# Perceiver layer on one core: exponential read straight from the score banks by ACT, its bounds applied afterwards in SBUF by DVE

## The chip, the cores and the metric

The kernel runs on one core of one Trainium2 chip. The metric is the device time of one execution in microseconds. TensorE is called PE here, VectorE DVE, ScalarE ACT, GpSimd POOL and SyncE SP.

## What is computed

One layer over 32 batches of 64 latents with 128 features: cross-attention of the latents to 128 context rows, causal linear attention with an exact-gelu feed-forward, and a mixture of eight experts. The change touches the softmax of the cross-attention only:

```python
attn = jnp.einsum('bhnd,bhsd->bhns', q, k) * scale      # scale = 64 ** -0.5
attn = jnp.clip(attn, -11.0, 11.0)
attn = jax.nn.softmax(attn, axis=-1)
out = jnp.einsum('bhns,bhsd->bhnd', attn, v)
```

The softmax is computed without subtracting a maximum: the kernel makes exp(clip(s)), multiplies it by the values with a column of ones behind them, and divides by what that column gives.

## The kernel before

The work is cut into 16 groups of two batches (128 latent rows). Five strands of work are in flight at once, one group apart each, and a step `s` runs all five: XF (cross-attention up to scores and values) for group s, XB (probabilities times values, output projection) for s-1, LF (front of the linear attention) for s-2, LB (its back) for s-3, and F (feed-forward and the logits of the expert gate) for s-4. There are 20 steps; steps 4 to 14 are a hardware loop, the others are unrolled. Each engine has its own list of work in a step, written out by hand in its function `step`, and runs it strictly in that order; engines meet through semaphores only. After the steps come the routing of rows to experts and the expert tiles, which the change leaves alone.

PSUM has eight banks, each counted by two semaphores: `bank_filled[n]` (PE has written) and `bank_drained[n]` (the last reader is done). XF owns banks 0 and 1 and takes them in turn: lat 0, ctx 1, t 0 to 3 on 0 1 0 1, then S00 on 0, V00 on 1, V01 on 0, S01 on 1, S10 on 0, V10 on 1, S11 on 0, V11 on 1. (Sbc are the scores of batch b of the group, heads 8c to 8c+7; Vbc its values.) XB has one bank, 2, for heads 0 to 3, then T0, T1 and the projection. PE may write a bank only when its previous contents are drained, and it waits in place: everything after the waiting work in its list waits too.

What the lists say around the change:

- PE: ..., XB heads 3, LB turn 0, **S00**, LB turn 1, V00, LF values 0, **XB turn 0** (`turn`, L462 to L467; it needs heads 3 divided, since all of XB shares bank 2), LB projection (L473), V01, XB turn 1, **S01**, feed-forward down (L541), LF scores (L504), XB projection, **S10**, V10, LF values 1, **r_inputs** (the transpose of `z_r`, L413, a wait for DVE), **S11**, V11, r_gate (L549, which needs `zr_t` from DVE), then LB heads of the next step.
- ACT: ..., LB turned 0 and 1 (`ot_l`), **x_exp 00**, copy V00, copy LF values 0, XB turned 0 (`ot_x`), f_gelu (a table load, four gelus, a table load back, L728 to L732), XB turned 1, copy V01, **x_exp 01**, **x_exp 10**, copy V10, copy LF values 1, **x_exp 11**, copy V11.
- DVE: ..., l_phi 3, **x_clip 00**, divide heads 3 of XB (L907, L908, `o_x`), in_stats, l_finish, **x_clip 01**, l_mask 0 (`a_t`, L895), l_normalise, f_finish, x_finish, r_normalise (`z_r`, the second L836), **x_clip 10**, l_mask 1, x_normalise, r_turned (`zr_t`, L964), in_normalise, **x_clip 11**, r_logits.

Before the change a score bank is drained by DVE: `x_clip` reads it, clips to +-88 (11 divided by the scale) into one of two SBUF buffers `clipped`, and counts up `bank_drained`; `x_exp` on ACT waits for that count, reads `clipped`, writes `probs` and counts `probs_ready`, for which `x_pv` on PE waits before its first product.

Of the kernel before, what the change touches and what calls it, by code (L numbers as in the profile page):

```python
# [3 lines left out]

NB, NL, D = 32, 64, 128
NC = 128
# [4 lines left out]
P = 128  # L11
NG = NB // 2
BG = NB // NG
# [9 lines left out]
SCALE = DH ** -0.5  # L23
CLIP = 11.0
# [32 lines left out]
def perceiver_layer(nc, x, ctx, wts, out, slots):  # L57
# [8 lines left out]
    ALU = mybir.AluOpType  # L66
    ACT = mybir.ActivationFunctionType
# [8 lines left out]
    XF = Banks(0, 2, ["lat", "ctx"] + [("t", k) for k in range(4)]  # L76
               + [("S", 0, 0), ("V", 0, 0), ("V", 0, 1), ("S", 0, 1), ("S", 1, 0), ("V", 1, 0),
                  ("S", 1, 1), ("V", 1, 1)], 2)
    XB = Banks(2, 1, [("heads", q) for q in range(4)] + [("T", 0), ("T", 1), "out"], 2)
# [8 lines left out]
    with es:  # L88
        def sb(name, shape, dt=F32):
            return es.enter_context(nc.sbuf_tensor(name, shape, dt))  # L90

        def sem(name):
            return es.enter_context(nc.semaphore(name))
# [25 lines left out]
        ctx_t = sb("ctx_t", [P, BG * NC])  # L119
        ctx_hi, ctx_lo = (sb(f"ctx_{part}", [P, BG * NC], F32R) for part in ("hi", "lo"))  # L120
        t_hi, t_lo = (sb(f"t_{part}", [P, H, P], F32R) for part in ("hi", "lo"))
        clipped = sb("clipped", [P, 2, 512])
        probs = sb("probs", [P, BG, H * NL])
        v_x = sb("v_x", [P, BG, H, DH + 1])
        o_x = sb("o_x", [P, INNER])
# [92 lines left out]
        bank_filled = [sem(f"bank_filled{n}") for n in range(8)]  # L218
# [23 lines left out]
        probs_ready = sem("probs_ready")  # L242
# [406 lines left out]
        def _(act):  # L649
# [28 lines left out]
            def taken(stage, name, g):  # L678
                act.wait_ge(bank_drained[stage.bank(name)], stage.count(name, g) + 1)
# [27 lines left out]
                copy_out(stage, ("T", c), g, ot[:, c * 512:(c + 1) * 512])  # L707

            def x_exp(g, b, c):
                n = 2 * b + c  # L710
                taken(XF, ("S", b, c), g)
                nc.scalar.activation(probs[:, b, c * 512:(c + 1) * 512], clipped[:, n % 2, :], ACT.Exp,  # L712
                                     scale=SCALE).then_inc(probs_ready, 1)

            def l_exp(g, k):

# [18 lines left out]
            def step(xf, xb, lf, lb, f, gi):  # L735
                on(xf, x_context)
                for k in range(4):
                    on(xf, x_t, k)
                    on(lf, l_exp, k)
                on(lb, turned, LB, ot_l, 0)  # L740
                on(lb, turned, LB, ot_l, 1)
                on(xf, x_exp, 0, 0)
                on(xf, x_values, 0, 0)
                on(lf, l_values, 0)
                on(xb, turned, XB, ot_x, 0)
                on(f, f_gelu)
                on(xb, turned, XB, ot_x, 1)
                on(xf, x_values, 0, 1)
                on(xf, x_exp, 0, 1)
                on(xf, x_exp, 1, 0)  # L750
                on(xf, x_values, 1, 0)
                on(lf, l_values, 1)
                on(xf, x_exp, 1, 1)
                on(xf, x_values, 1, 1)
# [35 lines left out]
        def _(dve):  # L790
            V = nc.vector
# [26 lines left out]
            def filled(stage, name, g):  # L818
                bank = stage.bank(name)
                dve.wait_ge(bank_filled[bank], stage.count(name, g) + 1)  # L820
                return ps[bank], bank_drained[bank]

            def taken(stage, name, g):

                dve.wait_ge(bank_drained[stage.bank(name)], stage.count(name, g) + 1)
# [57 lines left out]
                                       op0=ALU.max, op1=ALU.add).then_inc(drained, 1)  # L883

            def x_clip(g, b, c):
                n = 2 * b + c
                if n >= 2:
                    dve.wait_ge(probs_ready, g * (2 * BG) + (n - 1))
                bank, drained = filled(XF, ("S", b, c), g)
                V.tensor_scalar(clipped[:, n % 2, :], bank[:], -CLIP / SCALE, CLIP / SCALE,  # L890
                                ALU.max, ALU.min).then_inc(drained, 1)

            def l_mask(g, par):
                bank, drained = filled(LF, ("A", par), g)
# [75 lines left out]
            def step(xf, xb, lf, lb, f, gi):  # L970
# [16 lines left out]
                on(xf, x_t_low, 3)  # L987
                on(lf, l_phi, 3)
                on(xf, x_clip, 0, 0)
                on(xb, divide_heads, XB, 3, o_x, of_x)  # L990
                on(gi, in_stats)
                on(lb, l_finish)
                on(xf, x_clip, 0, 1)
                on(lf, l_mask, 0)
                on(lb, l_normalise)
                on(f, f_finish)
                on(xb, x_finish)
                on(f, r_normalise)
                on(xf, x_clip, 1, 0)
                on(lf, l_mask, 1)  # L1000
                on(xb, x_normalise)
# [55 lines left out]
            bank, drained = filled(R, "rank", 0)  # L1057
            totals = bank[:, NT * NE:2 * NT * NE].rearrange("p (t e) -> p t e", e=NE)
            now(V.tensor_copy(w[0], totals))
            a, b, reach = w[0], w[1], 1  # L1060
            while reach < NT:
                V.tensor_copy(b[:, 0:reach, :], a[:, 0:reach, :])  # L1062
                now(V.tensor_tensor(b[:, reach:, :], a[:, reach:, :], a[:, 0:NT - reach, :], ALU.add))  # L1063
                a, b, reach = b, (w[2] if b is w[1] else w[1]), 2 * reach
# [230 lines left out]
```

## Time and profile before

| what | value |
|---|---|
| median of 3 runs | 672.28 us (669.47 to 673.09) |
| the profiled execution, own time | 672.04 us |
| its span, first to last instruction | 670.2 us |
| PE busy | 563.2 us, 84% |
| DVE busy | 399.9 us, 60% |
| ACT busy | 349.2 us, 52% |
| POOL busy | 124.9 us, 19% |
| mean granted clock of PE | 0.934 |
| one step of the hardware loop | 31.06 us (r_inputs at 308.88 and again at 339.94) |

The span is shorter than the execution's own time by 1.8 us, which lies around it. A timeline row gives the start from the span's beginning, the duration in us, the engine, the line in kernel.py, the operation, what it writes and reads, and in brackets how long the engine sat idle before it and who ended the wait. Consecutive rows of a pipelined engine can overlap: what counts for the sum is the distance from start to start.

### The profile page before, as it was taken

To read this page: it belongs to the slowest core of one execution; us is meant where nothing else is said; L and a number is where in the kernel's file an instruction comes from. 1 tells how busy PE (TensorE), PEld (TensorE's weight loads), DVE (VectorE), ACT (ScalarE), POOL (GpSimd) and SP (SyncE) were. 2 spreads that over 40 slices of the span, in tenths; PEclk is the share of its full clock that TensorE was granted. 3 is DMA by queue.
4 is the path that set the end of the run, shared out by engine and by line. 5 is a ranking of instruction groups with operands and counts; after the bars stand their busy time and mean duration, and the time that the engine had idled before them with its cause. 6 is when DMAs were issued, how large, how long until landed. Compare 5 with 4: busy or idle time off the path is not lost. (4 is left out here: it accounts for less than half of the span.)

```text
span 670.2 us, 18056 instructions
## 1 busy us (share of the span) xinstructions
PE 563.2 (84%) x6270; PEld 492.8 (74%) x6271; DVE 399.9 (60%) x1300; ACT 349.2 (52%) x642; POOL 124.9 (19%) x210
## 2 busy tenths in 40 slices
PE   0868899999999999999999999999998865205995
PEld 0856779897887979797979788797977754205995
DVE  0355667767586767667576767676665542502664
ACT  0235546575666666575747566666656323102552
POOL 4010111202112021212020211202020000072444
PEclk9979999999999999999999999999999677556999
DMA  8600000000000000000000000096000000023330
GB/s 223 181 0 10 9 10 2 9 2 8 0 8 0 8 8 0 8 0 8 0 8 0 8 0 8 0 241 205 2 2 1 1 2 0 0 94 99 90 84 13
DMA packets 25920, 22.69 MB, mean 34 GB/s; under 512 B 4038, under 2 KB 22001, under 8 KB 25888
## 3 DMA queue, kind: packets, MB, share of 16 engines
q1 hardware_dynamic: 22352, 18.43, 9.8%
q0 software_dynamic: 1808, 3.82, 2.0%
q8 instruction: 20, 0.33, 0.2%
q10 hardware_dynamic: 1728, 0.01, 0.1%
q14 instruction: 12, 0.10, 0.0%
HBM read 15.94 MB, written 6.84 MB: 34 GB/s over the span
## 5 line engine op out<-in xcount | busy, mean ns | idle before, releaser
L712 ACT ACTIVATE probs<-clipped 128x512 f32<-128x512 f32 x64 | 40.3, 630 | 86.7 <-DVE clipped L890 86.6
L433 PE MATMUL bank<-lat_t,attn_weights 128*128 128x128 f32 x512 | 73.8, 289 | 0.4 <-DVE t_lo L874 0.3
L485 PE MATMUL bank<-h_t,attn_weights 128*128 128x128 f32 x512 | 69.6, 281 | 0.6 <-DVE h_t L868 0.6
L433 PEld LDWEIGHTS bank<-lat_t,attn_weights 128*128 128x128 f32 x512 | 63.8, 196 | 4.0 <-DVE t_lo L874 0.5
L485 PEld LDWEIGHTS bank<-h_t,attn_weights 128*128 128x128 f32 x512 | 63.8, 196 | 1.4 <-issue 1.0
L881 DVE SCALAR_TENSOR_TENSOR qk_t<-bank,phi_exp 128x512 f32<-128x512 f32 x64 | 44.3, 692 | 31.4 <-ACT phi_exp L722 31.0
L890 DVE TENSOR_SCALAR clipped<-bank 128x512 f32<-128x512 f32 x64 | 44.0, 687 | 20.5 <-PE bank L421 20.4
L718 ACT ACTIVATE neg_relu<-bank 128x512 f32<-128x512 f32 x64 | 38.2, 598 | 30.8 <-PE bank L485 30.8
L694 ACT ACTIVATE t_hi<-bank 128x512 fp32r<-128x512 f32 x64 | 38.2, 596 | 30.5 <-PE bank L433 30.5
L874 DVE TENSOR_TENSOR t_lo<-bank,t_hi 128x512 fp32r<-128x512 f32 x64 | 44.1, 689 | 16.7 <-ACT t_hi L694 14.5
L1186 POOL TENSOR_TENSOR rstd_in<-var_in,minus_half 128x3 f32<-128x3 f32 x16 | 13.8, 864 | 190.0 <-DVE var_in L830 181.9
L457 PE MATMUL bank<-v_x,probs 128*64 128x65 f32 x1024 | 43.9, 227 | 3.4 <-ACT v_x L683 2.0
L457 PEld LDWEIGHTS bank<-v_x,probs 128*64 128x64 f32 x1024 | 35.2, 137 | 13.0 <-issue 6.2
L522 PE MATMUL bank<-v_l,a_t 64*64 64x65 f32 x1024 | 40.2, 232 | 1.4 <-DVE o_l L908 1.3
L722 ACT ACTIVATE phi_exp<-neg_relu 128x512 f32<-128x512 f32 x64 | 40.3, 630 | 2.0
L522 PEld LDWEIGHTS bank<-v_l,a_t 64*64 64x64 f32 x1024 | 35.9, 145 | 4.9 <-issue 2.6
L683 ACT ACTIVATE v_x<-bank 128x512 f32<-128x512 f32 x64 | 37.5, 586 | 0.0
L895 DVE TENSOR_TENSOR a_t<-bank,causal 128x512 f32<-128x512 f32 x32 | 22.0, 686 | 21.5 <-PE bank L504 21.5
L772 ACT ACTIVATE o_x<-e_w 128x512 f32 x24 | 15.0, 630 | 37.1 <-PE bank L606 20.3
L683 ACT ACTIVATE ot_l<-bank 128x512 f32<-128x512 f32 x32 | 18.9, 598 | 29.6 <-PE bank L466 29.5
L606 PE MATMUL bank<-ident,o_l 128*128 128x128 f32 x24 | 7.3, 306 | 31.7 <-DMA o_l<-slots_dram 30.1
L419 PE MATMUL bank<-t_hi,ctx_lo 128*128 128x512 f32 x64 | 30.9, 483 | 3.2 <-DVE clipped L890 3.1
(187 smaller groups left out, 1291.4 us busy)
## 6 DMA issues: line engine op xcount, KB each, us to landing
slots_dram<-empty_record SPq DMA_DIRECT2D x1, 3084.0 KB, 15.8
ctx_in<-in_ctx_dram SPq DMA_DIRECT2D x16, 128.0 KB, 2.1
e_w<-in_L_ffn_w_dram SPq DMA_DIRECT2D x1, 2048.0 KB, 21.4
attn_weights<-slots_dram SPq DMA_DIRECT2D x24, 64.5 KB, 2.0
o_l<-slots_dram SPq DMA_DIRECT2D x24, 64.0 KB, 1.8
state<-in_x_dram SPq DMA_DIRECT2D x1, 960.0 KB, 9.6
e_w<-in_L_xattn_Wq_dram SPq DMA_DIRECT2D x1, 512.0 KB
e_w<-in_L_xattn_Wkv_dram SPq DMA_DIRECT2D x1, 512.0 KB
```

The costliest lines, as they stand in the source:

```text
L433: last = mm(bank[:, m * P:(m + 1) * P], absorbed[:, 4 * k + m, :], lat_t[:], start=True, stop=True)
L457: last = mm(bank[b * NL:(b + 1) * NL, m * (DH + 1):(m + 1) * (DH + 1)], probs[:, b, h * NL:(h + 1) * NL], v_x[:, b, h, :], start=True, sto ...
L485: last = mm(bank[:, m * P:(m + 1) * P], w[:, c * P:(c + 1) * P], h_t[:], start=True, stop=True)
L522: last[n] = mm(banks[n][0][rows, m * (DH + 1):(m + 1) * (DH + 1)], a_t[rows, h % 2, h // 2, :], v_l[rows, h, :], start=True, stop=True)
L683: nc.scalar.activation(dst, src(bank), ACT.Copy).then_inc(drained, 1)
L694: nc.scalar.activation(t_hi[:, 4 * k:4 * k + 4, :], bank[:].rearrange("p (m t) -> p m t", m=4), ACT.Copy).then_inc(t_hi_ready, 1)
L712: nc.scalar.activation(probs[:, b, c * 512:(c + 1) * 512], clipped[:, n % 2, :], ACT.Exp, scale=SCALE).then_inc(probs_ready, 1)
L718: nc.scalar.activation(neg_relu[:, k % 2, :], bank[:], ACT.Relu, scale=-1.0).then_inc(relu_ready, 1)
L722: nc.scalar.activation(phi_exp[:, k % 2, :], neg_relu[:, k % 2, :], ACT.Exp, scale=-1.0).then_inc(phi_exp_ready, 1)
L874: V.tensor_tensor(t_lo[:, 4 * k:4 * k + 4, :], bank[:].rearrange("p (m t) -> p m t", m=4), t_hi[:, 4 * k:4 * k + 4, :].bitcast(F32), ALU.s ...
L881: V.scalar_tensor_tensor(out=qk_t[:, 4 * k:4 * k + 4, :].rearrange("p a b -> p (a b)"), in0=bank[:], scalar=0.0, in1=phi_exp[:, k % 2, :], ...
L890: V.tensor_scalar(clipped[:, n % 2, :], bank[:], -CLIP / SCALE, CLIP / SCALE, ALU.max, ALU.min).then_inc(drained, 1)
```

## The change

ACT's `x_exp` now waits for the score bank itself, reads it, writes `probs` and drains the bank. DVE's `x_clip` waits for the bank to be drained, then bounds the exponentials in place in `probs` between e^-11 and e^11, and counts `probs_ready`. The buffers `clipped` and DVE's wait for a free one are gone; ACT gets a wait, before the first exponential of a group, for the products that still read the previous group's `probs` (bank 2, heads 3). No list of work is reordered, and PE's and POOL's code is unchanged.

```diff
-        clipped = sb("clipped", [P, 2, 512])
...
             def x_exp(g, b, c):
-                n = 2 * b + c
-                taken(XF, ("S", b, c), g)
-                nc.scalar.activation(probs[:, b, c * 512:(c + 1) * 512], clipped[:, n % 2, :], ACT.Exp,
-                                     scale=SCALE).then_inc(probs_ready, 1)
+
+                if (b, c) == (0, 0) and not (isinstance(g, int) and g == 0):
+                    act.wait_ge(bank_filled[XB.bank(("heads", 3))], XB.count(("heads", 3), g - 1) + 1)
+                bank, drained = filled(XF, ("S", b, c), g)
+                nc.scalar.activation(probs[:, b, c * 512:(c + 1) * 512], bank[:], ACT.Exp,
+                                     scale=SCALE).then_inc(drained, 1)
...
             def x_clip(g, b, c):
-                n = 2 * b + c
-                if n >= 2:
-                    dve.wait_ge(probs_ready, g * (2 * BG) + (n - 1))
-                bank, drained = filled(XF, ("S", b, c), g)
-                V.tensor_scalar(clipped[:, n % 2, :], bank[:], -CLIP / SCALE, CLIP / SCALE,
-                                ALU.max, ALU.min).then_inc(drained, 1)
+                taken(XF, ("S", b, c), g)
+                part = probs[:, b, c * 512:(c + 1) * 512]
+                V.tensor_scalar(part, part, exp(-CLIP), exp(CLIP), ALU.max, ALU.min).then_inc(probs_ready, 1)
```

On DVE, in the hardware loop, from the last l_phi of a step to the division of heads 3 (`qk_t` is l_phi's output, `rden_x` and `o_x` the division's; `bank_filled0` and `bank_drained0` are the two counts of S00's bank). Before:

```order
L881 SCALAR_TENSOR_TENSOR qk_t<-bank,phi_exp 128x512 [waits phi_exp_ready,bank_filled3]
L820 REGISTER_ALU
L890 TENSOR_SCALAR clipped<-bank 128x512 [waits bank_filled0]
L820 REGISTER_ALU
L907 RECIPROCAL rden_x<-bank 128x4 [waits bank_filled2]
L813 REGISTER_ALU
L908 TENSOR_TENSOR o_x<-bank,rden_x 128x256 [waits x_step]
```

and now:

```order
L883 SCALAR_TENSOR_TENSOR qk_t<-bank,phi_exp 128x512 [waits phi_exp_ready,bank_filled3]
L827 REGISTER_ALU
L890 TENSOR_SCALAR probs<-probs 128x512 [waits bank_drained0]
L822 REGISTER_ALU
L906 RECIPROCAL rden_x<-bank 128x4 [waits bank_filled2]
L815 REGISTER_ALU
L907 TENSOR_TENSOR o_x<-bank,rden_x 128x256 [waits x_step]
```

The clip keeps its place ahead of the division, but waits for ACT's exponential in place of PE's scores.

On ACT, in the hardware loop, from LB's second turned tile to XB's first. Before:

```order
L683 ACTIVATE ot_l<-bank 128x512 [waits bank_filled6]
L679 REGISTER_ALU
L712 ACTIVATE probs<-clipped 128x512 [waits bank_drained0]
L683 ACTIVATE v_x<-bank 128x8x64 [waits bank_filled1]
L675 REGISTER_ALU
L683 ACTIVATE v_l<-bank 128x8x64 [waits bank_filled4]
L675 ISA
L683 ACTIVATE ot_x<-bank 128x512 [waits bank_filled2]
```

and now:

```order
L683 ACTIVATE ot_l<-bank 128x512 [waits bank_filled6]
L712 ISA
L675 REGISTER_ALU [waits bank_filled2]
L714 ACTIVATE probs<-bank 128x512 [waits bank_filled0]
L683 ACTIVATE v_x<-bank 128x8x64 [waits bank_filled1]
L675 REGISTER_ALU
L683 ACTIVATE v_l<-bank 128x8x64 [waits bank_filled4]
L675 REGISTER_ALU
L683 ACTIVATE ot_x<-bank 128x512 [waits bank_filled2]
```

The exponential stays behind `ot_l` and now reads the bank; one wait on bank 2 stands ahead of it.

## Rows read from the trace of the kernel before

**Rows 1.** The page, busy time, share of the span and instructions of PE.

```profile
PE 563.2 (84%) x6270; PEld 492.8 (74%) x6271; DVE 399.9 (60%) x1300; ACT 349.2 (52%) x642; POOL 124.9 (19%) x210
```

**Rows 2.** Timeline of PE in one step of the hardware loop.

```profile
328.86 0.60 PE L466 MATMUL bank<-ident,o_x 128*128 128x128 f32 x4
...
336.82 0.48 PE L419 MATMUL bank<-t_hi,ctx_lo 128*128 128x512 f32 x1
...
337.60 0.39 PE L419 MATMUL bank<-wv_hi,ctx_lo 128*128 128x512 f32 x1
...
338.76 0.39 PE L421 MATMUL bank<-wv_hi,h_hi 128*128 128x512 f32 x1
339.94 0.30 PE L413 MATMUL bank<-ident,z_r 128*128 128x128 f32 x1 [0.78 <-DVE z_r L836]
340.44 0.50 PE L419 MATMUL bank<-t_hi,ctx_lo 128*128 128x512 f32 x1 [0.21 <-DVE clipped L890]
...
341.59 0.50 PE L419 MATMUL bank<-wv_hi,ctx_lo 128*128 128x512 f32 x1 [0.17 <-ACT v_x L683]
...
342.40 0.28 PE L549 MATMUL bank<-gate_b_t,zr_t 128*128 128x8 f32 x2
```

**Rows 3.** Timeline of DVE over the same step.

```profile
309.25 0.68 DVE L895 TENSOR_TENSOR a_t<-bank,causal 128x512 f32<-128x512 f32 x1
...
310.35 0.29 DVE L964 COPY zr_t<-bank 128x128 f32<-128x128 f32 x1
...
327.23 0.69 DVE L890 TENSOR_SCALAR clipped<-bank 128x512 f32<-128x512 f32 x1 [0.74 <-PE bank L421]
327.83 0.17 DVE L907 RECIPROCAL rden_x<-bank 128x4 f32<-128x4 f32 x1
328.04 0.42 DVE L908 TENSOR_TENSOR o_x<-bank,rden_x 128x256 f32<-128x256 f32 x1
...
335.18 0.69 DVE L895 TENSOR_TENSOR a_t<-bank,causal 128x512 f32<-128x512 f32 x1 [1.35 <-PE bank L504]
...
339.45 0.34 DVE L836 TENSOR_SCALAR z_r<-records,mv_r,rstd_r 128x128 f32 x1
```

**Rows 4.** Timeline of ACT over the same step.

```profile
327.66 0.60 ACT L683 ACTIVATE ot_l<-bank 128x512 f32<-128x512 f32 x1 [0.53 <-PE bank L466]
328.16 0.63 ACT L712 ACTIVATE probs<-clipped 128x512 f32<-128x512 f32 x1
...
329.63 0.61 ACT L683 ACTIVATE ot_x<-bank 128x512 f32<-128x512 f32 x1
...
335.29 0.63 ACT L712 ACTIVATE probs<-clipped 128x512 f32<-128x512 f32 x1
```

**Rows 5.** DVE's groups by line and shape: count | busy us, mean ns | idle.

```profile
L836 DVE TENSOR_SCALAR z_in<-ctx_in,mv_in,rstd_in 128x128 f32<-128x128 f32 x32 | 9.6, 342 | 0.0
...
L868 DVE TENSOR_SCALAR lat_t<-bank,cols 128x128 f32<-128x128 f32 x16 | 6.6, 410 | 14.8 <-PE bank L413 14.8
...
L1029 DVE CAST wv_hi<-probs 128x2048 fp32r<-128x2048 f32 x1 | 1.2, 1227 | 0.0
```

**Rows 6.** Timelines of PE and ACT in steps 0 and 1, before the linear attention fills in.

```profile
54.12 0.69 PE L457 MATMUL bank<-v_x,probs 128*64 128x65 f32 x16 [0.93 <-ACT v_x L683]
...
63.67 0.66 PE L466 MATMUL bank<-ident,o_x 128*128 128x128 f32 x4 [0.64 <-DVE o_x L908]
...
74.09 0.69 PE L457 MATMUL bank<-v_x,probs 128*64 128x65 f32 x16 [0.83 <-ACT v_x L683]
...
64.36 0.60 ACT L683 ACTIVATE ot_x<-bank 128x512 f32<-128x512 f32 x1
```

**Rows 7.** PE in step 16; window behind it: PE, PEld, DVE, ACT, POOL busy, clock.

```profile
520.33 0.30 PE L413 MATMUL bank<-ident,z_r 128*128 128x128 f32 x1 [1.77 <-DVE z_r L836]
521.54 0.59 PE L549 MATMUL bank<-gate_b_t,zr_t 128*128 128x8 f32 x2 [0.92 <-DVE zr_t L964]
...
520.76:531.00 10.24, 8.86 (x85) 7.99 (x85) 4.23 (x15) 2.45 (x4) 0.75 (x2) 0.50 0.01 2
```

More of the change, by code:

```diff
@@ L3 @@
 from contextlib import ExitStack
+from math import exp
 NB, NL, D = 32, 64, 128
```

## The prediction

> **What bounds the kernel now.** I read the page first, then PE's waits, then the timelines of one loop step engine by engine. The page has PE busy for 84% of the span [rows 1], and DVE and ACT for much less, so the shares say only that PE is the candidate. PE's timeline of a step says where it is not busy: in a 31.06 us step of the hardware loop it sits idle three times, all near the step's end. It waits 0.78 us for `z_r` from DVE before r_inputs, then 0.21 us for DVE's clip to drain the bank that S11 wants, then 0.17 us for ACT's copy of V10 before V11 [rows 2]. The pattern stands in steps 4 to 15, twelve times. So the loop is bound by PE's work plus one chain through DVE that ends at `z_r`; a change in ACT or DVE is worth what it does to these waits, and to waits that have no length yet because their data come just in time.
>
> Two such places matter. XB's turn 0 starts on PE at 328.86 without a wait [rows 2], but needs heads 3 divided; DVE finishes that at 328.46 (328.04 + 0.42), directly behind clip 00 [rows 3]. That is 0.4 us of slack. And l_mask 0 on DVE starts at 335.18, when PE's LF scores come; it had waited 1.35 us, since clip 01 was long done [rows 3]. From l_mask 0 DVE goes in its fixed order to `z_r` (start 339.45), and PE goes on at 339.94.
>
> ACT is the third party. From `ot_l` at 327.66 it works without a pause: exponential 00 at 328.16, `ot_x` at 329.63, the gelu with its two table loads, exponential 01 at 335.29 [rows 4]. Today nobody but the probabilities, far later, waits for these exponentials. After the change DVE does.
>
> **The change, part by part.** The durations are those of one execution, whose own time is 672.04 us, 0.24 under the median; the sum is made against 672.04.
>
> *The exponential.* It reads PSUM in place of SBUF: 0.60 us as the copies out of a bank take, at most the 0.63 it takes now [rows 4]. I take 0.60. The 0.03 us are worth nothing. The extra wait on bank 2 is for products that stand ahead of S00 in PE's list, so it is met; it costs sequencer time behind a running `ot_l`, zero.
>
> *The clip.* No row has this operation from SBUF to SBUF at 128x512. Above, it is bounded by 0.69, what it takes from a bank [rows 3]. Below, by 0.31, a quarter of the 1227 ns of the 2048-element cast in SBUF [rows 5]. Between the two I go by the nearest pair, one operation in both memories: TENSOR_SCALAR over 128 elements takes 410 ns from a bank and 342 ns in SBUF [rows 5]; 68 ns less per 128 elements is 0.27 less for 512, so 0.42 us. The next DVE instruction starts 0.09 before a clip ends today (327.83 against 327.92), so I put it 0.34 behind the new clip's start.
>
> By the Trainium skill, page "VectorE: DVE Perf Modes", the perf-mode tier table gives a 32-bit tensor_scalar two elements per cycle in SBUF and one with any PSUM operand. Its section on the TRN2 errata has 58 + 512/2 cycles at 0.96 GHz for such an instruction, an estimate of 0.33 us, by which the sum below would be some 3 us lower; its hint that SBUF sources pay a fixed extra latency is not seen in the pair of rows above.
>
> *Place one, XB's turn 0.* Exponential 00 ends at 328.76. DVE's clip 00, which started at 327.23, now starts at about 328.81. The reciprocal follows 0.34 behind, the division 0.21 behind that and takes 0.42, so heads 3 are divided at 329.78. PE goes on 0.06 later (in step 1 it waited for just this work [rows 6]), at 329.84 in place of 328.86: **1.0 us late**. There was 0.4 of slack; the change uses 1.4.
>
> *Place two, z_r.* PE's turn 0 feeds ACT's `ot_x`, which starts 0.69 behind a turn that had waited (63.67 to 64.36 [rows 6]): 330.53, against 329.63 now. ACT then works through to exponential 01 in 5.66 us as before (329.63 to 335.29): it starts at 336.19 and ends at 336.79. Clip 01 starts at 336.84 and l_mask 0 at 337.18, **2.0 us late**. What comes behind it on DVE is in fixed order and was not waiting for PE, so `z_r` and with it r_inputs on PE are 2.0 late: 341.94. PE itself is only 1.0 late there, its last LF matmul ends at 338.76 + 0.39 + 1.0 = 340.15. So the wait for `z_r` grows from 0.78 to **1.8 us**.
>
> *What comes back.* S10 is now drained by ACT, V10 copied right behind it, neither behind DVE's normalisations: both are done before 340.15. The waits of S11 and V11 go. S11 gets 0.25 back (its 0.21, and the restart). V10 follows S10 by 0.78 where nothing waits (336.82 to 337.60), V11 follows S11 by 1.15 [rows 2]: 0.37 back. V11's first matmul takes 0.50 in place of 0.39: 0.1 back. Together 0.72. r_gate then comes at 343.68; `zr_t` must be there. From `z_r`'s end at 341.79 DVE has clip 10 (0.42), then l_mask 1, behind whose start `zr_t` starts after 1.10 and takes 0.29 [rows 3]: 343.60. It just fits; it is what is late next. The last clip, 11, has PE's LB heads and three transposes in front of the first product that needs it.
>
> *The sum.* A step of the twelve costs 2.0 - 0.72 = 1.28, together 15.4 us. Steps 0 and 1 gain: PE waited there 0.93 and 0.83 us for V11's copy, which sat behind an exponential that sat behind a clip [rows 6]; both waits go, 1.8 us. Step 2 is even (division later by 0.4, V11 and the first product earlier). Step 3 has no gelu; it pays 1.0 at turn 0 and gets 0.3 back at V11: +0.7. Steps 16 to 19 have no softmax. 672.04 + 15.4 - 1.8 + 0.6 = **686.2 us**, 2.1% slower.
>
> **The rivals.**
>
> *The clock falls.* In step 16 PE was idle for 1.77 us before r_inputs and, after one 0.30 us transpose, for another 0.92; the granted clock went to 0.50 (1.2 GHz) from 520.76 to 531.00 [rows 7]. The new 1.8 us wait is as long as that one. Against: work follows it at once. For: it comes in eleven loop steps, and if it is some tenths longer nothing separates it from that case. One fall costs about 5 us (10.24 us at half clock, during which PE was busy for 8.86). With three, 701 us; with one, 691.
>
> *The clip is no faster in SBUF*, 0.69: 0.27 on turn 0, 0.27 more on `z_r`, and clip 10 makes `zr_t` late, so that r_gate waits for it. A step costs 1.9, in all 694 us, and the wait for `z_r` passes 2.1 us, so that clock falls come on top. Against it speak rows 5.
>
> *Faster.* Both engines have less to do (DVE by 64 times 0.27 us), and PE's waits for clips go. If DVE does not become late at the two places, the twelve steps gain 0.72 each and steps 0 and 1 their 1.8: 672.0 - 8.6 - 1.8 = 661.6 us. What decides is whether exponential 00 ends before 327.8, 1.1 us (clip, reciprocal, division) ahead of turn 0: in the rows it starts only at 328.16, because `ot_l` stands ahead of it on ACT [rows 4]. By the page named above and its ScalarE row (172 against 224 cycles fixed for a PSUM source) the exchange is a gain on both engines, which tells nothing of the order.
>
> *About even.* The delays are half of mine and what comes back pays for them, z_r late by 0.7: 672 us. Nothing in the rows hides them. That the change doesn't do what it says is excluded: the order of instructions shows the exponential reading the bank and the clip waiting for it.
>
> **How the numbers follow.** The forecast (clock holds in all or nearly all steps) gets 0.52; the clock rival 0.28; the slow clip 0.08; about even 0.06; faster 0.06. The sum's own error is some tenths of a us in each of twelve steps, 679 to 692. To hold eight in ten the range must reach three falls: 679 to 702. A measurement of this kernel can tell about 0.5%, 3.4 us, from no change. Slower by more: 0.88; within: 0.06; faster: 0.06.
>
> **What would show it.** PE's timeline: a wait of about 0.9 us before XB's turn 0, ended by DVE's `o_x`, new in every loop step; a wait for `z_r` of about 1.8; no wait before S11 and V11; a step of 32.3 us. DVE: clips of 0.42 us that wait for ACT, with an idle time of about 2.3 us before clip 00 in place of 0.74 [rows 3]. ACT: exponentials of 0.60 that wait for PE or for nothing. Clock: 1.00 up to step 15. Wrong it is if turn 0 has no wait, if clips take 0.69, or if the clock falls inside the loop.

## The result, and the profile after the change

The changed kernel takes 693.57 us (median of 4 runs, 688.84 to 697.19) against 671.03 for the kernel before on the same chip: a ratio of 1.0342, 95% interval 1.0302 to 1.0382, or 22.5 us more. The profiled execution took 693.99 us, its span 692.2.

Groups of the two operations that changed (busy us, mean ns, then idle time before them and its releaser). Before:

```profile
L712 ACT ACTIVATE probs<-clipped 128x512 f32<-128x512 f32 x64 | 40.3, 630 | 86.7 <-DVE clipped L890 86.6
...
L890 DVE TENSOR_SCALAR clipped<-bank 128x512 f32<-128x512 f32 x64 | 44.0, 687 | 20.5 <-PE bank L421 20.4
```

and now, with the busy times of the page above them:

```profile
PE 567.4 (82%) x6270; PEld 499.3 (72%) x6271; DVE 382.1 (55%) x1300; ACT 354.2 (51%) x642; POOL 125.7 (18%) x210
...
L714 ACT ACTIVATE probs<-bank 128x512 f32<-128x512 f32 x64 | 38.3, 598 | 63.7 <-PE bank L421 63.4
...
L890 DVE TENSOR_SCALAR probs<-probs 128x512 f32<-128x512 f32 x64 | 27.1, 424 | 77.6 <-ACT probs L714 77.5
```

DVE has 17.8 us less to do and the kernel is slower by 22.5: the work was never the point. The exponential takes 598 ns in place of 630, the clip 424 ns in place of 687, and the clip now waits for ACT 77.5 us in all. Those waits are the change's price on DVE, and what matters is who stands behind them. ACT sits idle for 63.7 us before the exponentials, of which PE's scores end 63.4: the added wait on bank 2 costs nothing that can be seen.

Timeline of PE in one loop step of the changed kernel. To compare it with [rows 2 to 4]: ACT's second `ot_l`, ahead of all that the change moves, starts at 304.52 here and at 327.66 there, so 23.14 us are to be added.

```profile
306.67 0.66 PE L466 MATMUL bank<-ident,o_x 128*128 128x128 f32 x4 [0.79 <-DVE o_x L907]
...
316.61 0.39 PE L421 MATMUL bank<-wv_hi,h_hi 128*128 128x512 f32 x1
318.77 0.30 PE L413 MATMUL bank<-ident,z_r 128*128 128x128 f32 x1 [1.76 <-DVE z_r L838]
318.98 0.47 PE L419 MATMUL bank<-t_hi,ctx_lo 128*128 128x512 f32 x1
...
319.75 0.39 PE L419 MATMUL bank<-wv_hi,ctx_lo 128*128 128x512 f32 x1
...
320.45 0.28 PE L549 MATMUL bank<-gate_b_t,zr_t 128*128 128x8 f32 x2
321.19 1.15 PE L522 MATMUL bank<-v_l,a_t 64*64 64x65 f32 x32 [0.46 <-issue]
```

XB's turn 0 waits 0.79 us for DVE's `o_x`, where it did not wait; the wait for `z_r` is 1.76 us in place of 0.78; S11 and V11 follow without one. And there is one new idle time, 0.46 us ahead of LB's heads (L522), labelled issue: PE waited there for nothing that the profile shows. DVE and ACT over the same step:

```profile
305.64 0.43 DVE L890 TENSOR_SCALAR probs<-probs 128x512 f32<-128x512 f32 x1 [2.29 <-ACT probs L714]
305.98 0.18 DVE L906 RECIPROCAL rden_x<-bank 128x4 f32<-128x4 f32 x1
306.19 0.42 DVE L907 TENSOR_TENSOR o_x<-bank,rden_x 128x256 f32<-128x256 f32 x1
...
313.65 0.43 DVE L890 TENSOR_SCALAR probs<-probs 128x512 f32<-128x512 f32 x1 [3.13 <-ACT probs L714]
313.99 0.69 DVE L894 TENSOR_TENSOR a_t<-bank,causal 128x512 f32<-128x512 f32 x1
...
318.28 0.34 DVE L838 TENSOR_SCALAR z_r<-records,mv_r,rstd_r 128x128 f32 x1
```

```profile
304.52 0.60 ACT L683 ACTIVATE ot_l<-bank 128x512 f32<-128x512 f32 x1 [0.53 <-PE bank L466]
305.01 0.59 ACT L714 ACTIVATE probs<-bank 128x512 f32<-128x512 f32 x1
...
307.36 0.60 ACT L683 ACTIVATE ot_x<-bank 128x512 f32<-128x512 f32 x1 [0.78 <-PE bank L466]
...
313.01 0.60 ACT L714 ACTIVATE probs<-bank 128x512 f32<-128x512 f32 x1
```

The chain can be read straight down: exponential 00 ends at 305.60, clip 00 starts at 305.64, the division ends at 306.61, PE's turn goes at 306.67, ACT's `ot_x` at 307.36, then the gelu, exponential 01 ends at 313.61, clip 01 starts at 313.65, l_mask 0 at 313.99 where it no longer waits for PE, `z_r` at 318.28.

A loop step in which the clock holds takes 32.6 us (r_inputs at 153.74 and at 186.37, for one) against 31.06. But the clock does not hold in all. The granted clock over the twelve steps, and in two of the stretches where it was at its lower level, 1.2 GHz (columns: us, then PE, PEld, DVE, ACT, POOL busy, then the clock):

```profile
150.00:480.00 330.00, 301.92 (x3540) 266.00 (x3542) 203.14 (x687) 198.43 (x348) 49.75 (x90) 0.97 0.09 23
286.50:289.90 3.40, 3.31 (x39) 2.90 (x38) 1.31 (x6) 1.00 (x2) 0.00 (x0) 0.50 0.13 39
385.50:392.30 6.80, 6.58 (x65) 5.94 (x64) 3.81 (x15) 1.85 (x4) 0.24 (x1) 0.50 0.07 19
```

Six times in the loop it fell, each time 0.4 to 1.5 us behind the start of r_inputs. Five falls last 3.4 us, of which four make their step 33.5 to 33.7 us (the fifth is in the loop's last step, which takes 33.1); one lasts 6.8 and makes its step 35.2. So each fall starts behind the wait for `z_r` and ahead of the issue time, which comes 2.0 to 2.5 us behind r_inputs. In the step whose r_inputs is at 186.37 the clock fell at 187.49, and no idle time is left before LB's heads:

```profile
187.66 0.63 PE L420 MATMUL bank<-wv_lo,ctx_hi 128*128 128x512 f32 x1
...
188.87 2.00 PE L522 MATMUL bank<-v_l,a_t 64*64 64x65 f32 x32
```

In the steps with a fall the issue time is 0.2 us or less, in the other five of the loop 0.41 to 0.50.

### The profile page after: what moved, and what is told of

Its sections match the earlier page's. It is cut to its first block and busy times, and to the rows that moved or that the text cites. A ratio compares the mean times of both kernels' runs of the same rounds, so it can differ in the third digit from the quotient of the medians.

```text
span 692.2 us, 18061 instructions
## 1 busy us (share of the span) xinstructions
PE 567.4 (82%) x6270; PEld 499.3 (72%) x6271; DVE 382.1 (55%) x1300; ACT 354.2 (51%) x642; POOL 125.7 (18%) x210
## 5 line engine op out<-in xcount | busy, mean ns | idle before, releaser
L714 ACT ACTIVATE probs<-bank 128x512 f32<-128x512 f32 x64 | 38.3, 598 | 63.7 <-PE bank L421 63.4
L890 DVE TENSOR_SCALAR probs<-probs 128x512 f32<-128x512 f32 x64 | 27.1, 424 | 77.6 <-ACT probs L714 77.5
L433 PEld LDWEIGHTS bank<-lat_t,attn_weights 128*128 128x128 f32 x512 | 65.2, 200 | 3.5 <-DVE lat_t L870 0.5
L522 PE MATMUL bank<-v_l,a_t 64*64 64x65 f32 x1024 | 43.8, 245 | 4.0 <-issue 2.5
L522 PEld LDWEIGHTS bank<-v_l,a_t 64*64 64x64 f32 x1024 | 39.3, 157 | 7.5 <-issue 5.5
L688 ACT ACTIVATE ctx_t<-bank,cols 128x256 f32<-128x256 f32 x16 | 9.0, 565 | 47.5 <-PE bank L413 47.5
L473 PE MATMUL bank<-attn_weights,ot_x 128*128 128x128 f32 x256 | 32.8, 281 | 0.0
```

The lines of the kernel that those rows point to most:

```text
L433: last = mm(bank[:, m * P:(m + 1) * P], absorbed[:, 4 * k + m, :], lat_t[:], start=True, stop=True)
L473: last = mm(bank[:, 0:D], ot[:, c * P:(c + 1) * P], wo[:, c, :], start=(c == 0), stop=(c == 7))
L522: last[n] = mm(banks[n][0][rows, m * (DH + 1):(m + 1) * (DH + 1)], a_t[rows, h % 2, h // 2, :], v_l[rows, h, :], start=True, stop=True)
L714: nc.scalar.activation(probs[:, b, c * 512:(c + 1) * 512], bank[:], ACT.Exp, scale=SCALE).then_inc(drained, 1)
```

## The experiments

All are timed against the kernel before on the same chip; its median was 669.24 us on the chip of e1 to e4, 671.19 on that of e5 to e8, and 669.18 on that of e9 to e11, while the expectations of e1 to e4 were worked out from the 672.04 us of the prediction. "As changed" means the rest is the changed kernel. The first four ask where the time is lost, the others what the new idle time does. What was to be told apart: the two-place theory of the prediction (DVE stands behind ACT ahead of heads 3's division and ahead of l_mask 0), `z_r` alone, or a cost of reading the bank on ACT.

### e1_old00 and e2_old01: one exponential by the old route

```diff
+        clipped = sb("clipped", [P, 2, 512])
...
             def x_exp(g, b, c):
...
+                if (b, c) in ((0, 0),):          # e2_old01: ((0, 1),)
+                    act.wait_ge(bank_drained[XF.bank(("S", b, c))], XF.count(("S", b, c), g) + 1)
+                    nc.scalar.activation(probs[:, b, c * 512:(c + 1) * 512], clipped[:, c, :], ACT.Exp,
+                                         scale=SCALE).then_inc(probs_ready, 1)
+                    return
...
             def x_clip(g, b, c):
+                if (b, c) in ((0, 0),):          # e2_old01: ((0, 1),)
+                    bank, drained = filled(XF, ("S", b, c), g)
+                    V.tensor_scalar(clipped[:, c, :], bank[:], -CLIP / SCALE, CLIP / SCALE,
+                                    ALU.max, ALU.min).then_inc(drained, 1)
+                    return
```

> The first exponential of a group (00) goes by the old route again (clip from the bank by DVE, exponential from SBUF by ACT), the other three by the new one. Two-place theory: turn 0 of XB is on time again, exponential 01 ends at 335.9 on the step's scale in place of 336.8, so z_r is 1.1 us late, PE's wait for it is 1.8 to 1.9 us and the clock falls go on as in the changed kernel. A step without a fall 31.06 + 1.1 - 0.72 + 0.26 = 31.7 us; 678 to 685 us in all. Rival 'z_r alone' (the wait before turn 0 is absorbed later anyway): no gain over the changed kernel, 690 to 694. Rival 'reading the bank costs' (ACT in the bank slows PE, by the exponential): three quarters of the 22.5 us, 688.

> Exponential 01 alone goes by the old route. Two-place theory: PE waits 0.8 us before turn 0 as in the changed kernel, but l_mask 0 is no longer behind ACT, so the wait for z_r is back at 0.8 us, and with it the clock holds at 1.00 through the loop. A step 31.06 + 0.9 - 0.72 + 0.26 = 31.5; 675 to 678 us. Rival 'z_r alone': about 665, faster than before. Rival 'reading the bank costs': 688.

e1_old00: 680.35 us, ratio 1.0142 (1.0087 to 1.0197). e2_old01: 673.0 us, ratio 1.0048 (1.0030 to 1.0067). Timeline of PE, a step of e1_old00:

```profile
247.70 0.30 PE L414 MATMUL bank<-ident,z_r 128*128 128x128 f32 x1 [1.88 <-DVE z_r L844]
250.17 1.15 PE L523 MATMUL bank<-v_l,a_t 64*64 64x65 f32 x32 [0.49 <-issue]
```

and of e2_old01:

```profile
236.43 0.66 PE L467 MATMUL bank<-ident,o_x 128*128 128x128 f32 x4 [0.81 <-DVE o_x L918]
247.56 0.30 PE L414 MATMUL bank<-ident,z_r 128*128 128x128 f32 x1 [0.80 <-DVE z_r L844]
```

With 00 by the old route the wait before turn 0 is gone and the one for `z_r` stays, 1.88 us; a step without a fall takes 31.75 us and the clock falls six times in the loop. With 01 by the old route it is the other way round: turn 0 waits 0.81, `z_r` 0.80, every loop step takes 31.68 us and the clock is 1.00 throughout. Each place costs its own share, and neither rival fits: `z_r` alone would have made e2 faster than before, a cost by the exponential would have put both at 688. (e2 is 2 us under its expectation; the kernel before is 3 us lower on this chip.)

### e3_old0001: both by the old route

The same edit with ((0, 0), (0, 1)).

> Exponentials 00 and 01 by the old route, 10 and 11 by the new one. Two-place theory: both waits are gone, z_r's wait is 0.8 us, the waits before S11 and V11 stay away: step 30.6 us, 663 to 666 us, faster than the kernel before by about 1%. Rival 'reading the bank costs': half of the 22.5 us, 682.

659.98 us, ratio 0.9850 (0.9825 to 0.9874). In a step PE waits only for `z_r`, and for the issue time:

```profile
241.36 0.30 PE L414 MATMUL bank<-ident,z_r 128*128 128x128 f32 x1 [0.80 <-DVE z_r L844]
243.83 1.15 PE L523 MATMUL bank<-v_l,a_t 64*64 64x65 f32 x32 [0.50 <-issue]
```

The step is 30.67 us. So the second half of the change (S10 and S11 drained by ACT) is a gain of 0.4 us in each step, and more in the first steps. The time is 3 us below the expectation, as the kernel before is on this chip.

### e4_late: all four by the new route, DVE's list reordered

```diff
                 on(lf, l_phi, 3)
-                on(xf, x_clip, 0, 0)
                 on(xb, divide_heads, XB, 3, o_x, of_x)
                 on(gi, in_stats)
+                on(xf, x_clip, 0, 0)
                 on(lb, l_finish)
-                on(xf, x_clip, 0, 1)
...
                 on(f, r_normalise)
-                on(xf, x_clip, 1, 0)
+                on(xf, x_clip, 0, 1)
                 on(lf, l_mask, 1)
...
                 on(gi, in_normalise)
+                on(xf, x_clip, 1, 0)
                 on(xf, x_clip, 1, 1)
```

> All four exponentials by the new route, but DVE's list is reordered: clip 00 behind in_stats, clip 01 behind r_normalise, clip 10 beside clip 11. Nobody on PE's path stands behind a clip that waits for ACT. Two-place theory: 663 to 666 us, z_r's wait 0.8 us, no clock fall in the loop. Rival 'reading the bank costs': no change against the changed kernel, 693. If the late clips hold up the first product of the next group, PE waits there for DVE's probs, and the time is 1 to 5 us higher.

658.82 us, ratio 0.9823 (0.9794 to 0.9852), a step of 30.68 us. Timeline of PE at a step's end, and its clock over the twelve steps:

```profile
241.09 0.30 PE L413 MATMUL bank<-ident,z_r 128*128 128x128 f32 x1 [0.80 <-DVE z_r L838]
...
243.56 1.15 PE L522 MATMUL bank<-v_l,a_t 64*64 64x65 f32 x32 [0.50 <-issue]
```

```profile
150.00:480.00 330.00, 317.09 (x3847) 282.48 (x3845) 218.61 (x735) 214.55 (x378) 51.71 (x94) 1.00 0.10 26
```

The wait for `z_r` is back at 0.80 us, turn 0 of XB has none, and the clock holds. All exponentials read the bank here, and nothing of the 22.5 us is left: reading the bank on ACT costs nothing that can be seen, and the clips moved behind the division and behind `z_r` hold nobody up. What made the change slow is the place of two clips in DVE's list.

### e5_swap: S11 ahead of r_inputs on PE, as changed otherwise

```diff
-                on(f, r_inputs)
                 on(xf, x_scores, 1, 1)
+                on(f, r_inputs)
```

> The changed kernel with one pair of PE's list exchanged: S11 ahead of r_inputs. S11 no longer needs DVE (its bank is drained by ACT), so it fills 0.78 us of the wait for z_r; the one idle time of 1.75 us becomes about 1.0 before r_inputs and about 0.6 before r_gate, which now comes early for zr_t. Theory (the long idle time is what makes the clock fall): 1.00 throughout the loop, step 31.9 to 32.1 in place of 32.6, 678 to 682 us. Rival (falls come from the total of idle time in the step, or from elsewhere): as many falls as before, 685 to 688.

The theory fell, and so did the rival, which had 685 to 688: 700.41 us, ratio 1.0429 (1.0388 to 1.0471). Timeline of PE at a step's end, and its clock over the twelve steps:

```profile
255.66 0.30 PE L413 MATMUL bank<-ident,z_r 128*128 128x128 f32 x1 [1.03 <-DVE z_r L838]
257.21 0.39 PE L549 MATMUL bank<-gate_b_t,zr_t 128*128 128x8 f32 x2 [0.56 <-DVE zr_t L963]
258.13 2.00 PE L522 MATMUL bank<-v_l,a_t 64*64 64x65 f32 x32 [0.53 <-issue]
```

```profile
150.00:480.00 330.00, 301.64 (x3456) 263.47 (x3455) 200.46 (x671) 191.38 (x335) 48.37 (x88) 0.95 0.06 16
```

S11 fills 0.7 us of the wait for `z_r`, and r_gate waits 0.56 for `zr_t` in its place, because DVE's order is what it was. Even the one step of the loop without a fall takes 32.65 us, no less than in the changed kernel. PE's three pauses are no longer than 1.06 us each, and yet the clock fell in ten of the twelve steps, 2.1 to 2.6 us behind r_inputs; most of these take 34.0 to 34.1 us. The longest single pause is not what decides. LB's heads, 1.15 us long at the full clock, take 2.00 here.

### e6_unroll and e8_late_unroll: PE's loop written out

```diff
-            steps(pe, step)
+            for s in range(NG + LAG):
+                step(*([s - lag if 0 <= s - lag < NG else None for lag in range(LAG + 1)]
+                       + [s + 1 if s + 1 < NG else None]))
```

> The changed kernel with PE's loop over steps 4 to 14 written out, all other engines as they are. Theory (the 0.4 to 0.5 us before LB's heads is PE's instruction supply around the loop's branch, which the waits before S11 and V11 covered in the kernel before): the idle time before L522 labelled issue is gone, step 32.1 to 32.2, 687 to 690 us. Rival (it is a wait for data or for DVE): no change, 693. A longer program that has to be fetched could also make it slower.

> The late clips of e4_late with PE's loop written out. Theory (instruction supply at the branch): step 30.67 - 0.45 = 30.2 us, 652 to 655 us. Rival (data or DVE): no change, 659.

e6_unroll (as changed otherwise): 681.14 us, ratio 1.0154 (1.0120 to 1.0188). e8_late_unroll (the late clips): 654.73 us, ratio 0.9763 (0.9728 to 0.9798). The idle time labelled issue is gone in both; a step of e6_unroll takes 32.04 us in place of 32.6, one of e8_late_unroll 30.08 in place of 30.68. In e6_unroll PE still waits 1.75 us for `z_r`, as long as in the changed kernel, and the clock is 1.00 throughout the loop:

```profile
250.19 0.30 PE L413 MATMUL bank<-ident,z_r 128*128 128x128 f32 x1 [1.75 <-DVE z_r L840]
```

```profile
150.00:480.00 330.00, 302.81 (x3665) 266.47 (x3665) 211.69 (x722) 203.58 (x358) 51.92 (x94) 1.00 0.10 28
```

So the issue time costs 0.56 us a step, 6 us in all, and the written-out loop has no falls either: that is why the gain, 12.4 us, was about twice the expected one. That PE's back branch is behind the issue time is borne out inside one trace too: behind the last step of the loop, where nothing branches back, 0.05 us of it is left in e4_late and 0.08 in e7_late_swap, against 0.40 to 0.54 behind the others. Why the falls went is not shown. In the changed kernel they start ahead of the issue time of their step, and the wait of 1.75 us that they follow is here as before. The mean granted clock was 0.935 to 0.943 in all four executions of e6_unroll, and 0.919 to 0.926 in those of the changed kernel.

### e9_before_unroll: the same on the kernel before

> The kernel before with PE's loop written out. Theory (before the change the waits in front of S11 and V11 gave PE's sequencer time to get past the branch): the step stays at 31.06 us, no more than 0.1 less; 668 to 671 us. Rival (the branch cost the kernel before as much as the changed one): step 30.5, 664 to 666.

670.82 us, ratio 1.0030 (1.0014 to 1.0045); a step of 31.19 us.

```profile
248.36 0.50 PE L419 MATMUL bank<-t_hi,ctx_lo 128*128 128x512 f32 x1 [0.21 <-DVE clipped L892]
...
249.51 0.50 PE L419 MATMUL bank<-wv_hi,ctx_lo 128*128 128x512 f32 x1 [0.19 <-ACT v_x L685]
...
252.39 0.69 PE L457 MATMUL bank<-v_x,probs 128*64 128x65 f32 x16 [0.23 <-DVE lat_t L870]
```

Before the change, the branch at the loop's end cost nothing: its time lay under the waits of S11 and V11. The change removed these, and the branch came to light; what else may hide in that issue time was not taken apart. (The written-out loop is 0.13 us a step slower there, with a wait for `lat_t` before the first product.)

### e10_swap_unroll: e5_swap with PE's loop written out

> e5_swap (S11 ahead of r_inputs) with PE's loop written out, so that the 0.5 us labelled issue behind r_gate is gone and about 1.0 + 0.55 us of idle time stay at the step's end. Theory (what counts for the clock is all of PE's idle time near one another at the step's end; 1.75 in one piece did not let it fall in e6_unroll): 1.00 throughout the loop, step 32.0 us, 680 to 683. Rival (idle time in several pieces is worse than in one, or the order of the transpose matters): falls in most steps, 690 or more.

This theory fell too, and the rival's falls came, if not its 690 us: 686.17 us, ratio 1.0246 (1.0218 to 1.0274), the executions from 683.87 to 694.02. The profiled one was the slowest, with eight falls in the loop, 1.7 to 2.5 us behind r_inputs; its steps take 32.03 us where the clock held and 33.5 where it fell.

```profile
254.49 0.30 PE L413 MATMUL bank<-ident,z_r 128*128 128x128 f32 x1 [1.03 <-DVE z_r L840]
256.05 0.39 PE L549 MATMUL bank<-gate_b_t,zr_t 128*128 128x8 f32 x2 [0.56 <-DVE zr_t L965]
```

Its pauses add up to 1.59 us and the clock falls; in e6_unroll one of 1.75 lets it hold. Neither the longest pause nor their sum decides, then; what was run between them differs (S11 ahead of the pause or behind it), and how the falls follow from that was not settled.

### e7_late_swap and e11_late_all: on from the late clips

> The late clips of e4_late and S11 ahead of r_inputs. The 0.8 us wait for z_r is filled by S11; r_gate then waits for zr_t about 0.5 us, which also covers the 0.5 us of issue at the loop's end. Step 30.67 - 0.8 + 0.5 - 0.4: 30.0 us, 651 to 654 us. Rival (r_gate's wait for zr_t takes all of it back): 657 to 659.

659.08 us, ratio 0.9836 (0.9806 to 0.9865), a step of 30.67 us as in e4_late. The rival held: r_gate waits 0.56 us for `zr_t`, LB's heads start 2.47 us behind r_inputs as in e4_late, and what S11 fills is all given back.

```profile
242.63 0.39 PE L549 MATMUL bank<-gate_b_t,zr_t 128*128 128x8 f32 x2 [0.56 <-DVE zr_t L963]
243.55 1.15 PE L522 MATMUL bank<-v_l,a_t 64*64 64x65 f32 x32 [0.53 <-issue]
```

e11_late_all is e4_late with the step loop of PE, ACT, DVE and POOL written out in `steps`:

```diff
-            for s in range(LAG):
-                step(*pairs(s))
-            with engine.Fori(LAG, NG - 1) as s:
-                step(s, s - 1, s - 2, s - 3, s - 4, s + 1)
-            for s in range(NG - 1, NG + LAG):
+            for s in range(NG + LAG):
                 step(*pairs(s))
```

> e4_late with the step loop of PE, ACT, DVE and POOL written out. PE's issue time goes as in e8_late_unroll, and DVE's chain to z_r loses its address arithmetic, by which the wait for z_r in the unrolled step 15 is 0.37 in place of 0.78 us. Step 30.1 - 0.4 = 29.7 us, 648 to 652 us. Rival (only PE's sequencer matters): 654 as e8_late_unroll; a program that long could also have to be fetched late, and be slower.

650.20 us, ratio 0.9718 (0.9696 to 0.9740), the fastest version of the study. A step takes 29.67 us, and the wait for `z_r` is 0.37 us, as it is in step 15 of the kernel before, which stands outside the loop:

```profile
268.53 0.30 PE L409 MATMUL bank<-ident,z_r 128*128 128x128 f32 x1 [0.37 <-DVE z_r L834]
```

The 0.4 us that the step gains over e8_late_unroll are this wait's. That they come from DVE's address arithmetic is the expectation's reading; ACT's and POOL's loops were written out in the same run, so it is not shown apart from theirs.

## Why the prediction was right, and where it was short

**Direction and mechanism** were right: both places were named, and both experiments that repair one of them repair only that one. Of the 24.3 us that the changed kernel's profiled execution loses between r_inputs of step 4 and that of step 15, 14.1 are the two places less what comes back, as forecast; 2.7 are a term that the sum did not have and 7.5 clock falls, which the forecast did without.

**The steps of the working**, on the scale of [rows 2] (23.14 us added to the times above): turn 0 of XB at 329.81, predicted 329.84; exponential 01 at 336.15, predicted 336.19; l_mask 0 at 337.13, predicted 337.18; r_inputs at 341.91, predicted 341.94; r_gate at 343.59, predicted 343.68. The clip took 424 ns, predicted 0.42; the exponential 598, predicted 0.60. The wait before turn 0 is 0.79, predicted 0.9; that for `z_r` 1.76, predicted 1.8. (The sum has a slip of 0.1 us: step 3 is worked out as +0.7 and enters as 0.6.)

The estimate of 0.33 us by the Trainium skill, page "VectorE: DVE Perf Modes", section on the TRN2 errata, was too low: the trace has 0.424. Two clips are in the chain to `z_r`, so by it the step would have come out 0.2 us short, and the sum 2 us lower, not the 3 that the prediction gives. With the doubled rate in the perf-mode tier table, on the same page of the Trainium skill, the trace agrees: 512 elements take 0.26 to 0.27 us less than the 0.69 from the bank [rows 3].

What came back (S11, V11, r_gate) was predicted as 0.72 and is 0.78 (r_inputs 1.97 late, r_gate 1.19), near enough. `zr_t` was in time.

**A term was missing.** The sum ended at r_gate. Behind it stands the loop's branch, which the two small waits had covered, and 0.46 us of issue time came to light (e6_unroll, e8_late_unroll, e9_before_unroll). The step without a fall takes 32.60 us, not the 32.34 of the sum: over the eleven distances from r_inputs of step 4 to that of step 15 this is 2.7 us. (Per step: 0.46, less 0.09 by which r_gate came earlier than predicted, less 0.1 that comes back up to the next step's `ot_l`.) The prediction asked of the removed waits only what they give back, and not what lay under them.

**The case.** The forecast was that the clock holds in all or nearly all steps. It fell in six, which the prediction itself had named as a sign of being wrong: the step "clock holds" failed and the clock rival came true, at another price: five falls cost about 1.0 us each and one 2.6, not 5. The price had been taken from the 10.24 us fall of [rows 7]; these falls lasted 3.4 and 6.8 us. Together they are 7.5 us of the eleven distances, which add up to 365.76 us (153.74 to 519.50).

The 5 us were too much for a fall of 10.24 us as well. From r_inputs of step 16 to that of step 17 it is 24.55 us in the kernel before, with a fall of 10.24; 23.44 in e8_late_unroll, with one of 6.83; and 22.37 in e7_late_swap, with one of 3.41. That is 1.1 us for each 3.4. And "work follows it at once" spoke less against falls than it seemed: the fall of [rows 7] began 0.43 us behind r_inputs, with most of the second pause, 0.92 us, still to come, and the falls of the changed kernel begin 0.4 to 1.5 us behind r_inputs.

That the measured time lies inside the range is in part luck. The range was stretched for three falls at 5 us; there were six that cost half of that together, and the missing term took part of the room.

**The balance** of the profiled executions: r_inputs of step 4 comes 0.2 us later than before, where 0.8 was predicted; from there to step 15 it is 24.3 us more, predicted 14.1; behind it 2.5 us less, predicted 0.7 less. Together 22.0 us of span against 14.2. Behind step 15, 0.8 us come back up to r_inputs of step 16, as predicted, and 1.1 up to that of step 17, where the fall lasts 6.8 us here and 10.24 before; the rest was not taken apart. Steps 0 and 1 gained as predicted in kind: the wait for V11's copy ahead of step 2 (0.83 [rows 6]) went, and of the one ahead of step 1 (0.93) 0.76 stayed, so that the first product of step 2 comes 1.3 us earlier and not 1.8. Step 2, called even, gained another 1.0, and step 3 lost 0.6 of the predicted 0.7.

**The rivals.** Faster did not come, for the reason given, exponential 00 behind `ot_l`; e4_late shows that the time of that rival (661.6 us, 1.6% under the kernel before) is there once the clips stand elsewhere: its median is 1.6% under that of the kernel before on its chip, its ratio 0.9823. Its sum is not borne out: a loop step gained 0.38 us, not 0.72, since the branch took part of it, and the rest came outside the loop. The slow clip and a change without effect did not occur.

## What to carry to other kernels

When an operation in a hand-ordered list changes what it waits for, its place in the list has to be chosen anew: here the same four exponentials and clips of a group cost 22 us with the clips in the old places and gain 10 to 12 with them in new ones. Read who stands behind it on its engine, and how much slack each of them has. And ask of each wait that a change removes what it was covering, since the next thing under it (here a loop's branch) becomes the new wait.

## What the runs showed of the hardware

- PE's granted clock fell to 1.2 GHz 0.4 to 1.5 us behind a pause of 1.7 to 1.9 us in six of the twelve steps in the profiled executions of the changed kernel and of e1_old00, and in none of e6_unroll's with the same pause (1.75). It also fell 1.7 to 2.6 us behind r_inputs with pauses of 1.03 and 0.56 us (e10_swap_unroll, eight steps), and with 1.03, 0.56 and 0.53 (e5_swap, ten), but not with 0.8 and 0.5 (e4_late). What tells these cases apart was not found. A stretch at 1.2 GHz of 3.4 us costs 0.9 to 1.5 us of the step.
- The idle time at the back branch of PE's hardware loop is 0.5 us where no wait covers it; 0.56 to 0.6 us of a step went when the loop was written out, and nothing in the kernel before (e9_before_unroll).
- Writing out the loops of all four engines gained a further 0.4 us a step over writing out PE's alone (30.08 to 29.67), all of it in the wait for `z_r` (0.80 to 0.37). DVE's address arithmetic in the chain to `z_r` is the likely reason, and not shown apart from the other engines' loops.
